# A transformer layer's third modulation row: loaded later, multiplied in two halves

**Trace summary.** One profiled execution on the slowest core, in us unless ns is written; L12 is line 12 of the kernel. 1 busy time (PEld: TensorE's weight loads), 2 busy tenths in 40 slices (PEclk: granted clock), 3 DMA queues, 4 the chain that ended last, 5 costly groups with the idle time before them and its releaser, 6 DMA issues.

```text
span 1078.4 us, 16729 instructions; the slowest of 8 cores (1070.2 to 1078.4 us)
## 1 busy us (share of the span) xinstructions
PE 882.1 (82%) x5264; PEld 425.5 (39%) x5264; DVE 442.9 (41%) x763; ACT 470.9 (44%) x998; POOL 217.4 (20%) x182
## 2 busy tenths in 40 slices
PE   3636478899999998999476965998899999999992
PEld 0113244455544343444233423553344434443441
DVE  1468867921213623434565345642122222222221
ACT  3112133432345445565312235454565656655660
POOL 0100000000000000000000200333564446445642
PEclk9667699999999999999778886899999999999997
DMA  8899722366492399645994981555998889987986
GB/s 256 190 234 211 154 81 92 105 116 95 64 153 44 51 215 236 212 147 164 187 209 163 199 280 69 99 110 115 176 169 161 164 153 170 172 159 146 182 160 99
DMA packets 58697, 166.14 MB, mean 154 GB/s; under 512 B 7660, under 2 KB 7660, under 8 KB 58616
## 3 DMA queue, kind: packets, MB, share of 16 engines
q0 software_dynamic: 35536, 95.01, 52.5%
q1 hardware_dynamic: 23080, 70.06, 19.6%
HBM read 131.06 MB, written 67.64 MB: 184 GB/s over the span
## 4 chain that ended last, share of the span: by engine, by line
DMA 40%; PE 34%; issue 10%; DVE 8%; ACT 4%; SPq 2%; POOL 1%; DVEq 0%; POOLq 0%; ACTq 0%
DMA out<-ysb,idx 29%; PE psC L514 5%; DMA xo<-x 4%; PE psC L579 3%; PE psB L596 3%; PE psA L579 3%; PE psA L596 2%; DMA out<-xo 2%; PE psA L447 2%; DMA WM<-wmod 2%; PE psB L579 2%; DMA xb<-x 2%; DVE lnst L843 2%; SPq L1452 1%; PE psT L610 1%
## 5 line engine op out<-in xcount | busy, mean ns | idle before, releaser
L1357 POOL DMA_INDIRECT out<-ysb,idx x78 | 122.0, 1564 | 223.2 <-DMA out<-ysb,idx 131.3
L1322 ACT ACTIVATE hgT<-psC,shift,scale 128x128 bf16<-128x128 bf16 x312 | 113.3, 468 | 84.1 <-PE psC L672 84.1
L1322 ACT ACTIVATE hgT<-psT,shift,scale 128x128 bf16<-128x128 bf16 x312 | 113.2, 467 | 82.2 <-PE psT L672 78.1
L692 PE MATMUL psA<-EXP,hgT 128*128 x624 | 145.7, 388 | 4.0 <-issue 3.6
L692 PE MATMUL psB<-EXP,hgT 128*128 x624 | 144.4, 385 | 0.7 <-issue 0.2
L1122 DVE SCALAR_TENSOR_TENSOR ysb<-psB,wsl,gb 128x1024 f32<-128x1024 f32 x39 | 50.1, 1284 | 137.6 <-PE psB L697 126.1
L1122 DVE SCALAR_TENSOR_TENSOR ysb<-psA,wsl,gb 128x1024 f32<-128x1024 f32 x39 | 50.1, 1284 | 131.4 <-PE psA L697 118.2
L692 PEld LDWEIGHTS psA<-EXP,hgT 128*128 128x128 bf16 x624 | 60.8, 100 | 72.5 <-issue 10.6
L692 PEld LDWEIGHTS psB<-EXP,hgT 128*128 128x128 bf16 x624 | 60.5, 99 | 68.7 <-issue 6.6
L1343 POOL DMA_INDIRECT hg<-h2scr,idx x78 | 77.1, 988 | 21.0 <-issue 20.5
L610 PE MATMUL psT<-id,h2b 128*128 128x128 bf16 x256 | 21.9, 235 | 55.9 <-ACT h2T L1268 55.9
(11 more groups left out here) (228 smaller groups left out, 1292.9 us busy)
## 6 DMA issues: line engine op xcount, KB each, us to landing
xb<-x SPq DMA_DIRECT2D x32, 512.0 KB, 4.3
xo<-x SPq DMA_DIRECT2D x32, 512.0 KB, 5.7
EXP<-expw POOLq DMA_DIRECT2D x8, 2048.0 KB, 35.1
out<-xo SPq DMA_DIRECT2D x32, 512.0 KB, 6.4
WM<-wmod SPq DMA_DIRECT2D x16, 512.0 KB, 19.1
h2scr<-h2b SPq DMA_DIRECT2D x32, 256.0 KB, 5.9
WMB<-wmod POOLq DMA_DIRECT2D x2, 2048.0 KB, 30.4
WM<-wmod POOLq DMA_DIRECT2D x2, 2048.0 KB, 23.9
```

The source lines that it names most:

```text
L692: t.matmul(halves(y)[h], hgT[i % 3][:, k, :], pieces[w][0], start=(k == 0), stop=False)
L1322: m = s.activation(hgT[i % 3][:, k, :], psH[i % 2][:, 128 * k:128 * k + 128], AF.Identity, bias=shift[:, k, n:n + 1], scale=scale[:, k, n: ...
L1357: g.indirect_dma_start(dout[n], bass.IndirectOffsetOnAxis(idx[n][:, j:j + 1], 0), ysb[i % NYS], None, compute_op=ALU.add).then_inc(d_y[n], 16)
```

**Timings so far.**

| what | us |
|---|---|
| median of 3 executions | 1083.37 (1080.21 to 1083.56) |
| the profiled execution, its own time | 1080.03 |
| span of its slowest core in the trace | 1078.4 |
| WK's load: issued, us to landing | 39.37, 19.4 |
| row 2's load: issued, us to landing | 40.33, 39.8 |
| WQ's load: issued, us to landing | 48.54, 51.3 |
| row 3's load: issued, us to landing | 110.54, 21.0 |
| TensorE's granted clock, 60 to 100 us, then 170 to 240 us | 0.67, 1.00 of full speed |
| VectorE busy, 60 to 100 us | 28.23 of 40.00 |
| mean busy share of the DMA engines, 60 to 100, 150 to 190 us | 1.07, 0.24 to 0.32 |

**Task.**

```python
...
    # --- layer 0 (adaln) ---
    mod = (_silu(L0_c) @ L0_wmod).reshape(L0_c.shape[0], 6, 1, -1)
    sa, ca, ga, sb, cb, gb = (mod[:, 0], mod[:, 1], mod[:, 2], mod[:, 3], mod[:, 4], mod[:, 5])
    ga = (2 * (ga >= 0) - 1) * jnp.maximum(jnp.abs(ga), 0.25)
    gb = (2 * (gb >= 0) - 1) * jnp.maximum(jnp.abs(gb), 0.25)
    h = _layernorm(x, axis=-1) * (1 + ca) + sa
    x = x + ga * _L0_attn_ref(h, L0_attn_Wq, L0_attn_Wk, L0_attn_Wv, L0_attn_Wo, L0_attn_bo)
    h = _layernorm(x, axis=-1) * (1 + cb) + sb
    x = x + gb * _L0_ffn_ref(h, L0_ffn_gate_W, L0_ffn_gate_b, L0_ffn_expert_W, L0_ffn_expert_b)
    return x
```

**Patch.** Row 2 is multiplied in two halves of 512 columns, both into the second bank of `psC`, behind tiles 9 and 11 of the second sequence; VectorE copies each half out behind its tiles 12 and 14 of that sequence (counted from 0), and works the row out behind its last tile. GpSimd issues row 2's load once the first sequence's `gram_first` is done, and row 3's once both halves of row 2 are multiplied. The two `gk` that write the same bank next wait for the copies. The row's store moves behind the last x load of the norm stage.

```diff
--- before.py
+++ after.py
@@ -58,7 +58,9 @@
 
 
 
-ROW2_AT = 9
+
+
+ROW2_AT = (9, 11)
 
 GA, GE = 4, 9
 
@@ -304,6 +306,7 @@
 
     t_md = sem("t_md")
     t_row = sem("t_row")
+    t_row2 = sem("t_row2")
     t_gm = sem("t_gm")
     t_T = sem("t_T")
     t_ga = sem("t_ga")
@@ -381,22 +384,29 @@
             for k in range(NCHUNK):
                 part(1, 1, k, psA)
 
+        def mod_row2(h):
+
+            if h == 0:
+                t.wait_ge(d_wmj, 16)
+            t.wait_ge(s_t, ROW2_AT[h] + 1)
+            for k in range(NCHUNK):
+                m = t.matmul(psC[0:N_SEQ, 512:1024], csil[:, k, :],
+                             WMB[0][:, k, 512 * h:512 * h + 512],
+                             start=(k == 0), stop=(k == NCHUNK - 1))
+            m.then_inc(t_row2, 1)
+
         def mod_row(j):
             if j < 4:
                 t.wait_ge(d_wmj, 16 * (j - 1))
             else:
                 t.wait_ge(d_wm4[j - 4], 16)
-            if j == 2:
-                ps = (psC[0:N_SEQ, 512:1024], psG[0:N_SEQ, :])
-                t.wait_ge(v_rep, 2)
-            else:
-                ps = halves(psC[0:N_SEQ, :])
-                if j == 3:
-                    t.wait_ge(s_g, 2 * GE)
-                elif j == 4:
-                    t.wait_ge(s_t, 4 * NCHUNK)
-                else:
-                    t.wait_ge(v_mid, 2 * MID)
+            ps = halves(psC[0:N_SEQ, :])
+            if j == 3:
+                t.wait_ge(s_g, 2 * GE)
+            elif j == 4:
+                t.wait_ge(s_t, 4 * NCHUNK)
+            else:
+                t.wait_ge(v_mid, 2 * MID)
             W = WMB[0] if j < 4 else WM4[j - 4]
             if j in (3, 4):
 
@@ -465,9 +475,7 @@
 
             us = range(4 * c, 4 * c + 4)
             if c == 0:
-                if n == 0:
-                    t.wait_ge(v_row, 1)
-                else:
+                if n:
                     t.wait_ge(s_t, 2 * NCHUNK)
                     t.wait_ge(v_mid, 1)
             for u in us:
@@ -506,6 +514,8 @@
                     t.wait_ge(v_row, 2)
             elif n == 0:
                 t.wait_ge(s_t, w)
+                if w - 1 in ROW2_AT:
+                    t.wait_ge(v_rs, ROW2_AT.index(w - 1) + 1)
             elif w >= 2:
                 t.wait_ge(s_t, x - 1)
             if i < NCHUNK - 1 and h == 0:
@@ -703,8 +713,6 @@
         for i in range(NT):
             turn(i)
             gram_first(i)
-            if i == ROW2_AT:
-                mod_row(2)
         for c in range(4):
             gram_rest(0, c)
         for w in range(NT):
@@ -715,6 +723,8 @@
             if w:
                 energy(0, w - 1)
             gram_first(NT + w)
+            if w in ROW2_AT:
+                mod_row2(ROW2_AT.index(w))
         energy(0, NT - 1)
         for c in range(4):
             gram_rest(1, c)
@@ -791,13 +801,12 @@
 
         def mod_row(j):
             ps = psC[0:N_SEQ, :]
-            v.wait_ge(t_row, j - 1)
             if j == 2:
-                for h, p in enumerate((psC[0:N_SEQ, 512:1024], psG[0:N_SEQ, :])):
-                    v.tensor_copy(halves(mrow[0])[h], p).then_inc(v_rs, 1)
                 v.wait_ge(v_rs, 2)
                 ps = mrow[0]
-            elif j == 5:
+            else:
+                v.wait_ge(t_row, j - 2)
+            if j == 5:
                 v.wait_ge(d_modw, 16)
             cols = psC[:, 0:16].rearrange("p (k n) -> p k n", n=N_SEQ)
             if j == 3:
@@ -819,6 +828,10 @@
                 v.wait_ge(v_rs, b + 3)
                 v.scalar_tensor_tensor(mrowb, mrow[1], 2.0, mrow[0],
                                        ALU.mult, ALU.mult).then_inc(v_row, 1)
+
+        def row2_half(h):
+            v.wait_ge(t_row2, h + 1)
+            v.tensor_copy(halves(mrow[0])[h], psC[0:N_SEQ, 512:1024]).then_inc(v_rs, 1)
 
         def gates():
 
@@ -1136,8 +1149,10 @@
             if i:
                 ln_stats(i)
             ln_norm(i)
-            if i == ROW2_AT + 1:
-                mod_row(2)
+            for h in range(2):
+                if i == min(NT + ROW2_AT[h] + 3, NU - 1):
+                    row2_half(h)
+        mod_row(2)
         energies(0)
         block_diagonal(0)
         mod_row(3)
@@ -1364,15 +1379,15 @@
 
         g.wait_ge(d_wm[1][5], 16)
         g.dma_start(WK, wview(dwk)).then_inc(d_wk, 16)
-        g.wait_ge(t_md, 2)
-        mod_row(2, WMB[0], d_wmj)
         g.wait_ge(t_md, 4)
         g.dma_start(WQ, wview(dwq)).then_inc(d_wq, 16)
         g.dma_start(trib, dtri).then_inc(d_cst2, 16)
         g.dma_start(gatew, wview(dgw)).then_inc(d_cst2, 16)
         g.dma_start(borow, dbo).then_inc(d_cst2, 16)
         g.dma_start(gbrep, dgbr).then_inc(d_cst2, 16)
-        g.wait_ge(t_row, 1)
+        g.wait_ge(t_ga, 1)
+        mod_row(2, WMB[0], d_wmj)
+        g.wait_ge(t_row2, 2)
         mod_row(3, WMB[0], d_wmj)
         g.wait_ge(v_ln, LN * NU)
         g.dma_start(WVT, wview(dwvt)).then_inc(d_wvt, 16)
@@ -1460,8 +1475,7 @@
                 for n in range(N_SEQ):
                     y.dma_start(dout[n][0:TRASH, :], zero).then_inc(d_z, 16)
                     y.dma_start(h2scr[n][0:TRASH, :], zerob).then_inc(d_z, 16)
-            if i == NT + 2:
-                row_out(2)
+        row_out(2)
         for i in range(2):
             out_load(i)
         y.wait_ge(d_modw, 16)
```

**Effect.** Change in run time: -0.54%.

| | before | after |
|---|---|---|
| median, us | 1083.46 (lowest 1080.21) | 1076.22 (1074.23 to 1076.76) |
| ratio to before, with its 95% interval | | 0.9946 (0.9922 to 0.9969) |
| profiled execution, us | 1080.03 | 1076.67 |
| span of its slowest core, us | 1078.4 | 1075.0 |
| mean of the eight cores' spans, us | 1074.8 | 1068.8 |

A forecast was written before the change was run, and what follows sets the result against it. VectorE was taken to pace the first sequence's norm and TensorE the second's; -9.46 (stop) + 3.46 (matmuls) + 0.5 (late WVT) = -5.5 us gave 1077.9 us, between 1074 and 1082.5.

The forecast's parts named there:

- The stop: First sequence's norm, VectorE between tiles 10 and 11: waiting for row 2's matmuls and working on it, 9.46 us taken out.
- The matmuls in the second sequence: Second sequence's norm, paced by TensorE: two halves of eight 512-column matmuls, 1.73 us each, add 3.46 us.
- The load's move out of the crowded start: Row 2's load leaves the start but WQ takes its queue place: VectorE's 9.6 us wait for an x tile stays.
- The copies: Second sequence's norm: VectorE's copies of row 2's halves, behind tiles 12 and 14, should hold nobody up.
- Working the row out: VectorE's work on row 2, 3.8 us, falls into its 10.22 us idle before the energies.
- The strongest way to the other side: VectorE's lead shrinks, both gk wait 4.4 us each, WVT 3 us late: about 1089 us; chance of slower 0.05.
- a late WVT: WVT's load queues behind row 3's, lands about 253 us, first used at 254: 0 to 1 us taken as cost.
- the sum of 5.5: Whole kernel: -9.46 + 3.46 + 0.5 = -5.5 us, giving 1077.9 us.
- later stages would keep the shift: Stages after the two norms follow in order and should keep the shift of -5.5 us.

**Why the prediction was right.**

The main cause of the measured gain is that VectorE no longer stops in the norm of the first sequence to wait for the third modulation row and work it out. That stop took 10.14 us in the mean of the cores (from the end of tile 10 to the end of tile 11, 14.56 us before and 4.42 after). The 16 matmuls of the row in the second sequence's norm gave 3.34 us of it back. The rest, less 0.6 us by which tile 10 came later, is the 6.2 us by which VectorE's first work on the first sequence's energies starts earlier, and 6.0 us of them are left in the mean span of the cores; the measured ratio says 5.9 us. For the later tile 10 no run shows a cause: three kernels whose programs are the same up to that tile had it at 103.5, 103.9 and 104.2 us, and the changed one at 104.5.

- The stop, VectorE's wait for the row's matmuls and its own work on the row, was put at 9.46 us, read on the slowest core. Right in kind and a little small: five cores had 9.5 us and three had 11.2. With VectorE's work on the row moved three tiles later and nothing else changed, the 4.7 us of waiting for TensorE went, and the kernel took 1077.0 us against 1081.5; with load and matmuls left where they were, VectorE's two copies three tiles later and the rest of its work behind the last tile, 9.0 us of the stop went, and it took 1069.5.
- The matmuls in the second sequence were put at 3.46 us, from the pace of eight of them. They measured 1.82 us for each half, 3.64 in all, and 3.34 in the means of the stretch from the first sequence's tile 15 to the energies, which are good to about 1 us. With only two of the sixteen matmuls left, that stretch was as short as before, 96.6 against 96.4 us, where the change took 99.8.
- The load's move out of the crowded start was expected to bring nothing, since WQ takes its place in the queue. So it was: VectorE waits for an x tile near 78 us, 9.70 us before and 9.97 after, and with the load put back to its old place the kernel had the same ratio, 0.9947 against 0.9946. The page "DMA: Bandwidth & Descriptors" of the Trainium skill says in "Queues, rings and completion order" that each DMA engine takes turns between the queues that have work for it. By that an x load shares the engines with whichever weight is at the head of GpSimd's queue, and it is the same to it whose weight that is. The measured waits agree, though no run here shows the turns themselves.
- The copies were expected to hold nobody up, and held nobody up: no gk, the product that writes the same bank of PSUM next, waited for one on any core. Working the row out, put at 3.8 us, took 4.1, all of it in time in which VectorE was idle before. The strongest way to the other side that was named, two gk that wait a good part of a tile each, did not come, although its condition did in part. VectorE's lead shrank until two of its tiles waited 1.4 us for ScalarE, which still left 6.21 us before the energies.
- For a late WVT 0.5 us were added, and this was not needed: WVT landed 26.6 us after an issue at 216.8, at 243.4, and was first used at 253.8. It had been taken to need another 20 us behind row 3's load, but row 3 landed at about 231 and WVT only 12 us later. The small errors add up to the 0.7 us by which the marks beat the sum of 5.5: 0.7 too little for the stop, 0.5 too much here and 0.1 too much for the matmuls, less the 0.6 us by which tile 10 came later. That the forecast came so near is in part luck, since the stop was too small and the later tile 10 was not foreseen, and the two nearly cancel.
- That later stages would keep the shift was assumed from their order. Row 3's matmuls start 6.2 us earlier, and the spans end 6.0 us earlier. From the energies to the end the cores took 842.2 us before and 842.4 after; over all six kernels it was 839.3 to 842.5, so later stages can move by 3 us, and the closeness here is partly luck too.

Half of the change was not needed for its gain. The matmuls cost 3.3 us in the stage that TensorE paces, and nothing that shows in the first sequence's norm, where TensorE waits for VectorE anyway, once VectorE is not made to wait for them. The kernel that keeps load and matmuls at their old place and only postpones VectorE's part took 1069.5 us, against 1076.2 for the change. Not all of these 6.7 us are the mechanism's: without the added matmuls (3.6) but with two copies in the first norm (1.2) 2.4 are accounted for. An earlier tile 10 (1.0 us), a second norm that was another 0.6 us shorter and the later stages, which took 3.1 us less, make up the rest in the traces, and no run shows that they would come again.

**What to carry to other kernels.**

For each stage read which engine sets its pace, and move work away from that engine in that stage, not whole jobs: here VectorE's part of a small job was worth moving, and TensorE's part was better left where TensorE waited anyway. A consumer that is put directly behind its producer in another engine's program pays the producer's time as well; three tiles of distance took 4.7 us off the stop and about 3.8 off the kernel, for one changed number. When cores differ by more than the effect, marks of the stages read on all cores and averaged tell the terms apart better than the total, whose interval is five us wide. How well depends on the stage: where VectorE sets the pace the means agreed to 0.02 us, and where TensorE does they scattered by 1.7 us for the same work.

**What the runs showed of the hardware.**

TensorE's granted clock goes between two levels in these traces, and cores that run the same program do not get the same one in the same stretch. VectorE's stop in the first norm, before the change, was 9.5 us on five cores and 11.2 on three, nothing between. The timeline of TensorE on one of the three, from the tile in front of the row to the midst of the row's sixteen matmuls of 512 columns:

```profile
102.92 0.61 PE L437 MATMUL psT<-id,HR 128*128 128x128 bf16 x8 [2.74 <-DVE lnst L858]
...
105.72 0.63 PE L411 MATMUL psC<-WMB,csil 128*2 128x512 bf16 x1
106.14 0.63 PE L411 MATMUL psG<-WMB,csil 128*2 128x512 bf16 x1
106.57 0.63 PE L411 MATMUL psC<-WMB,csil 128*2 128x512 bf16 x1
...
107.90 0.38 PE L411 MATMUL psC<-WMB,csil 128*2 128x512 bf16 x1
108.11 0.38 PE L411 MATMUL psG<-WMB,csil 128*2 128x512 bf16 x1
108.33 0.38 PE L411 MATMUL psC<-WMB,csil 128*2 128x512 bf16 x1
```

The first start 0.43 us apart and the later ones 0.21, which is 1.2 and then 2.4 GHz. "TensorE: Matmul & The Clock Gate" of the Trainium skill gives 426.7 and 215.7 ns for 512 columns under "Wait — 56ns, not 53.3ns?", and the trace agrees. TensorE had been idle for 2.74 us before its work on that tile, began it at the faster level and fell to the slower one within it. On the slowest core, one of those with a stop of 9.5 us, it had been idle for 1.28 us there, and all sixteen ran at the faster level.

The same is seen between tile 15 and the energies. In the kernel that left load and matmuls in the first norm and postponed VectorE's part, this stretch took 93.4 to 93.5 us on three cores and 96.3 to 96.9 on the other five. The windows of core 0 (96.8 us) and then of core 1 (93.5 us) of that kernel; the columns are the stretch, its length, busy us and instructions of each engine, the granted clock, the DMA engines' share and GB/s:

```profile
130.00:140.00 10.00, 8.90 (x52) 5.00 (x53) 3.40 (x5) 4.47 (x7) 0.00 (x0) 0.83 0.29 103
140.00:150.00 10.00, 9.68 (x73) 6.04 (x70) 9.02 (x18) 1.08 (x4) 0.00 (x0) 1.00 0.34 105
150.00:160.00 10.00, 7.44 (x34) 3.41 (x35) 3.22 (x5) 4.07 (x9) 0.00 (x0) 0.83 0.18 54
160.00:170.00 10.00, 8.73 (x63) 4.73 (x61) 8.41 (x15) 4.10 (x8) 0.00 (x0) 1.00 0.30 100
```

```profile
130.00:140.00 10.00, 10.00 (x70) 6.25 (x69) 6.69 (x11) 2.48 (x5) 0.00 (x0) 1.00 0.25 94
140.00:150.00 10.00, 7.13 (x50) 4.15 (x49) 5.57 (x10) 3.53 (x8) 0.00 (x0) 1.00 0.33 105
150.00:160.00 10.00, 8.73 (x62) 4.67 (x61) 7.92 (x14) 3.81 (x7) 0.00 (x0) 1.00 0.17 55
160.00:170.00 10.00, 8.73 (x67) 4.89 (x65) 8.76 (x16) 4.70 (x9) 0.00 (x0) 1.00 0.33 106
```

Core 0 was granted 0.83 in two of the four stretches and core 1 the full clock in all; from 170 to 220 us both had 1.00. By estimate, a mean of 0.83 between 0.5 and 1 is 3.4 us of 10 at half speed, which does the work of 1.7 us; two such phases cost 3.4 us, and the two cores differ by 3.3. That is as much as the change gave back, and it is paid where TensorE sets the pace, as in most of this stretch. Both cores run the same program. What makes the clock fall on one and not on the other was not tried.
